# A decoder's second mixture of experts: shared tiles at both ends, row sends moved into the stage, weight casts on VectorE

## The edit

In the attention stage GpSimd no longer sends the last three half sequences (the second half of sequence 14, both of sequence 15): 12 indirect DMAs. The first half of sequence 14 is still sent there, but counted on another semaphore, which the stage's end does not wait for. The mixture stage's GpSimd program opens with those 12 sends, and the DMA queue waits for them before it loads any routed rows; the late expert weights are loaded ahead of that wait. The tile order becomes nine shared tiles, then routed tiles with one shared tile after every fourth pair, and four shared tiles at the end. The casts of the shared and the routed gate and up weights move from GpSimd to VectorE.

```diff
--- before.py
+++ after.py
@@ -935,6 +935,8 @@
         earg_ready, e_ready = sem("earg_ready"), sem("e_ready")
         hit_ready, pos_ready, pos_taken, dst_ready = sem("hit_ready"), sem("pos_ready"), sem("pos_taken"), sem("dst_ready")
         sent = sem("rows_sent")
+        if not masked:
+            st.last_sent = sem("last_rows_sent")
         gates_ready, picked = sem("gates_ready"), sem("experts_picked")
         d_steps = sem("dve_steps")
         counted, tiles_ready = sem("counted"), sem("tiles_ready")
@@ -1046,13 +1048,14 @@
                 pool_rstd(pool, st, var, rstd, n % U, varr, rstdr, epsr, n + 1)
 
             def slots_out(n, t, first):
+                landed = st.last_sent if n >= B - U else sent
                 pool.wait_ge(dst_ready, n + 1)
                 pool.sem_inc(st.pool_passed, 1)
                 for j in range(first, first + 2):
                     pool.indirect_dma_start(
                         out=st.xs1, out_offset=bass.IndirectOffsetOnAxis(ap=st.slot1[:, TB * n + t, j:j + 1], axis=0),
                         in_=st.rows1[:, TB * n + t, :], in_offset=None, bounds_check=DUMP1 - 1,
-                        oob_is_err=False).then_inc(sent, 16)
+                        oob_is_err=False).then_inc(landed, 16)
 
             if EARLY:
                 pool.memset(vp[:, :, :, :, DH:32], 0.0).then_inc(vp_preset, 1)
@@ -1072,6 +1075,8 @@
                 else:
                     at(p - 3, rstd_of)
                     at(p - 2, add_bias)
+                    if p >= B + 3:
+                        continue
                     at(p - 5, slots_out, 1, 0)
                     at(p + 1, low_queries)
                     at(p - 5, slots_out, 1, 2)
@@ -1079,7 +1084,7 @@
                     at(p + 1, low_keys)
                     at(p - 4, slots_out, 0, 2)
             if not masked:
-                pool.wait_ge(sent, 16 * TB * topk * B)
+                pool.wait_ge(sent, 16 * TB * topk * (B - U))
 
         @block.tensor
         def _(pe):
@@ -2454,7 +2459,10 @@
 
 def moe1_stage(nc, st, d, out):
 
-    ORDER = [None] + [r for k in range(E1 // 2) for r in (2 * k, 2 * k + 1, None)][:-1]
+    FIRST, REST, PACE = 9, 4, 4
+    ORDER = [None] * FIRST + [r for k in range(E1 // 2) for r in (2 * k, 2 * k + 1, None if k % PACE == PACE - 1 else -1)]
+    ORDER = [r for r in ORDER[:-1] if r != -1] + [None] * REST
+    assert ORDER.count(None) == B
     TILES = len(ORDER)
     TILE_OF = {r: n for n, r in enumerate(ORDER) if r is not None}
     SHARED_OF = {n: i for i, n in enumerate(n for n, r in enumerate(ORDER) if r is None)}
@@ -2537,10 +2545,9 @@
                 for k in range(2):
                     sp.dma_start(x[:, q % XP, k], rows[:, k]).then_inc(x_loaded[q % XP], 16)
 
-            load_rows(0)
-            load_rows(1)
             load_experts(sp, d, w_late, EARLY1, LATE, w_loaded)
-            for q in range(2, PAIRS):
+            sp.wait_ge(st.last_sent, 16 * TB * K1 * U)
+            for q in range(PAIRS):
                 load_rows(q)
             for r in range(E1 - YB, E1):
                 until_sent(sp, r)
@@ -2551,13 +2558,6 @@
 
         @block.gpsimd
         def _(pool):
-            def widen(r):
-                if r == EARLY1:
-                    pool.wait_ge(w_loaded, 16 * 3)
-                if r >= U:
-                    pool.wait_ge(gu_ready, TILE_OF[r - U] + 1)
-                pool.tensor_copy(w13[:, r % U], expert(r)[:, 0:2 * D]).then_inc(w13_ready, 1)
-
             def send(r):
                 pool.wait_ge(dest_ready, r // 2 + 1)
                 pool.wait_ge(y_ready, r + 1)
@@ -2568,13 +2568,18 @@
                         in_=y[:, r % YB, t, :], in_offset=None, bounds_check=N * K1 - 1,
                         oob_is_err=False).then_inc(y_sent[r % YB], 16)
 
-            pool.tensor_copy(w13s[:], st.w_early[:, EARLY1, 0:2 * D]).then_inc(w13s_ready, 1)
-            for r in range(U):
-                widen(r)
+            def last_rows(n, t):
+                for j in range(K1):
+                    pool.indirect_dma_start(
+                        out=st.xs1, out_offset=bass.IndirectOffsetOnAxis(ap=st.slot1[:, TB * n + t, j:j + 1], axis=0),
+                        in_=st.rows1[:, TB * n + t, :], in_offset=None, bounds_check=DUMP1 - 1,
+                        oob_is_err=False).then_inc(st.last_sent, 16)
+
+            for n, t in ((B - 2, 1), (B - 1, 0), (B - 1, 1)):
+                last_rows(n, t)
             for r in range(E1):
-                if r + U < E1:
-                    widen(r + U)
                 send(r)
+
             def rstd_of(g):
                 first, last = GROUPS[g][0], GROUPS[g][-1]
                 u = slice(first % W, last % W + 1)
@@ -2747,6 +2752,13 @@
                 dve.wait_ge(silu_ready, n + 1)
                 dve.tensor_tensor(h[:, n % U, :], sg[:, n % U, :], bank(GATE + n % U)[:, 1, :], ALU.mult).then_inc(h_ready, 1)
 
+            def widen(r):
+                if r == EARLY1:
+                    dve.wait_ge(w_loaded, 16 * 3)
+                if r >= U:
+                    dve.wait_ge(gu_ready, TILE_OF[r - U] + 1)
+                dve.tensor_copy(w13[:, r % U], expert(r)[:, 0:2 * D]).then_inc(w13_ready, 1)
+
             def add_shared(n):
                 i = SHARED_OF[n]
                 dve.wait_ge(down_done, n + 1)
@@ -2787,11 +2799,17 @@
                 dve.bn_aggr(var[:, u, 0, :], stats[:, u, 0, :])
                 dve.bn_aggr(var[:, u, 1, :], stats[:, u, 1, :]).then_inc(varr, 1)
 
+            dve.tensor_copy(w13s[:], st.w_early[:, EARLY1, 0:2 * D]).then_inc(w13s_ready, 1)
             for n in range(-2, TILES):
                 if n + 2 < TILES:
                     low(n + 2)
                 if 0 <= n + 1 < TILES:
                     hidden(n + 1)
+                if n == 0 - (FIRST == 1):
+                    for r in range(U):
+                        widen(r)
+                if n + 1 < TILES and ORDER[n + 1] is not None and ORDER[n + 1] + U < E1:
+                    widen(ORDER[n + 1] + U)
                 if n >= 0 and ORDER[n] is None:
                     add_shared(n)
                 if n + 1 < TILES and ORDER[n + 1] is not None and ORDER[n + 1] % 2 == 0:
```

## The computation

```python
x = _layernorm(x + _L1_xattn_ref(x, ctx_1024, ctx_1024, ...), axis=-1)
x = _layernorm(x + _L1_ffn_ref(x, gate_w, bias, W1, W3, W2, sw1, sw3, sw2), axis=-1)

def _L1_ffn_ref(x, gate_w, bias, W1, W3, W2, sw1, sw3, sw2):   # E = 32 experts, K = 4, capacity C = 256 rows
    scores = jax.nn.sigmoid(X @ gate_w.T)
    _, idx = jax.lax.top_k(scores + bias[None, :], K)
    w = take_along_axis(scores, idx); w = w / sum(w)
    pos = running count of the expert's earlier rows; valid = pos < C
    xe[eid, posc] = X rows                                # scatter to the experts
    h = silu(einsum('ecd,edi->eci', xe, W1)) * einsum('ecd,edi->eci', xe, W3)
    ye = einsum('eci,eid->ecd', h, W2)
    out = sum over the 4 picks of ye[eid, posc] * w       # gather back
    out = out + silu(X @ sw1.T) * (X @ sw3.T) @ sw2.T     # shared expert
```

## Where the time went without the edit

| what | value |
|---|---|
| median of 3 runs | 2682.08 us (2680.32 to 2689.19) |
| profiled execution, its own time | 2676.86 us |
| its span | 2675.2 us |
| TensorE / VectorE / ScalarE / GpSimd busy | 90% / 70% / 43% / 38% of the span |
| granted TensorE clock, 2440 to 2500 us (half of full speed is 1.2 GHz) | 0.60 |
| granted TensorE clock, 2500 to 2620 us | 1.00 |
| TensorE busy, 2440 to 2500 us | 22.6 of 60 us |
| DMA busy share, 2620 to 2640 us | 1.02 (412 GB/s) |

### Profiler output for the unedited kernel

How to read it: one execution, slowest core, us unless ns; L and a number is a source line. 1 busy time by engine, 2 the same in 40 slices (tenths; PEclk the granted TensorE clock), 3 DMA queues, 4 the chain that set the end, 5 groups by cost and what they waited for, 6 DMA issues and landing times. The chain is left out here.

```text
span 2675.2 us, 52316 instructions
## 1 busy us (share of the span) xinstructions
PE 2419.8 (90%) x18343; PEld 2029.3 (76%) x18343; DVE 1885.2 (70%) x5093; ACT 1137.1 (43%) x2096; POOL 1019.3 (38%) x1426
## 2 busy tenths in 40 slices
PE   3999998899999799999999999997896899996797
PEld 2887787566665599999999999996774666664692
DVE  6999994577777566667767677666674588886464
ACT  2656554455555422222222222222482566653562
POOL 3555554111111164316735345111112145554672
PEclk8999999899999899999999999998998999997899
DMA  3334101324321110012212202114002345320428
GB/s 115 104 112 147 61 1 24 84 69 120 82 64 49 64 65 32 30 42 99 74 36 69 79 28 74 34 31 144 24 1 67 77 116 134 84 73 2 139 86 320
DMA packets 164253, 204.45 MB, mean 76 GB/s; under 512 B 21060, under 2 KB 138351, under 8 KB 164081
## 3 DMA queue, kind: packets, MB, share of 16 engines
q1 hardware_dynamic: 134576, 155.45, 19.7%
q0 software_dynamic: 15648, 23.70, 2.7%
q10 hardware_dynamic: 13856, 23.07, 2.4%
HBM read 95.76 MB, written 75.45 MB: 64 GB/s over the span
## 5 line engine op out<-in xcount | busy, mean ns | idle before, releaser
L2026 PE MATMUL m_gu<-m_x_hi,m_w_hi 128*128 128x256 f32 x1632 | 460.7, 282 | 2.0 <-DVE m_x_lo L2088 2.0
L2026 PE MATMUL m_gu<-m_x_hi,m_w_lo 128*128 128x256 f32 x1632 | 456.3, 280 | 0.0
L2026 PE MATMUL m_gu<-m_x_lo,m_w_hi 128*128 128x256 f32 x1632 | 456.2, 280 | 0.0
L2058 ACT ACTIVATE m_sg<-m_gu 128x256 f32<-128x256 f32 x408 | 156.6, 384 | 649.4 <-PE m_gu L2026 649.4
L2107 DVE TENSOR_TENSOR m_h<-m_sg,m_gu 128x256 f32<-128x256 f32 x408 | 171.3, 420 | 239.8 <-ACT m_sg L2058 237.1
L1406 ACT ACTIVATE x_pt<-x_ps 128x1024 f32<-128x1024 f32 x256 | 261.9, 1023 | 174.7 <-PE x_ps L1144 169.4
L2026 PEld LDWEIGHTS m_gu<-m_x_hi,m_w_hi 128*128 128x128 f32 x1632 | 309.8, 190 | 4.6 <-DVE m_x_lo L2088 2.4
L2026 PEld LDWEIGHTS m_gu<-m_x_lo,m_w_hi 128*128 128x128 f32 x1632 | 308.0, 189 | 0.0
L2026 PEld LDWEIGHTS m_gu<-m_x_hi,m_w_lo 128*128 128x128 f32 x1632 | 307.9, 189 | 0.0
L1542 DVE CUSTOM_DVE_ANT_0 x_ps<-x_ps,c_mb 128x256 f32<-128x256 f32 x512 | 201.5, 455 | 95.6 <-PE x_ps L1144 95.5
L2013 PE MATMUL m_yp<-m_w_hi,m_h_hi 128*128 128x256 f32 x816 | 238.8, 293 | 6.7 <-DVE m_h_lo L2109 6.3
(11 more groups left out here) (365 smaller groups left out, 5512.0 us busy)
## 6 DMA issues: line engine op xcount, KB each, us to landing
yt<-zero SPq DMA_DIRECT2D x8, 2048.0 KB, 10.7
m_yr<-yt SPq DMA_DIRECT2D x16, 1024.0 KB, 16.8
x_qpack<-x_qh SPq DMA_DIRECT2D x124, 128.0 KB
x_kpack<-x_kh SPq DMA_DIRECT2D x124, 128.0 KB
m_x<-xs SPq DMA_DIRECT2D x36, 258.0 KB, 2.7
xs<-zero SPq DMA_DIRECT2D x8, 1072.0 KB, 5.8
m_x<-xs SPq DMA_DIRECT2D x32, 268.0 KB, 3.0
c_cx<-in_ctx SPq DMA_DIRECT2D x32, 256.0 KB, 3.3
```

The lines of the kernel that those rows point to most:

```text
L2026: ins = pe.matmul(gu[:, m % 4, n, :], wp[n][:, c, m * P:m * P + P], xp_[:, c, :], start=(c == 0 and k == 0), stop=(c == KC - 1 and k == 2))
L2058: act.activation(sg[:, m % 4, :], gu[:, m % 4, 0, :], ACT.Silu).then_inc(silu_ready, 1)
```

## Measured

| kernel | median | lowest to highest | runs |
|---|---|---|---|
| before | 2686.09 us | 2668.92 to 2697.96 | 10 |
| changed | 2647.34 us | 2635.96 to 2662.58 | 10 |

A forecast was written before the change was run, and what follows sets the result against it. GpSimd's sends were taken to bound the kernel between stages, TensorE inside the mixture, sends then DMA at the tail. The terms -15.3 - 9.5 + 1.5 + 1.5 = -21.8 us gave 2660 us, range 2651 to 2671.

The forecast's parts named there:

- Pace of the tiles: Inside the mixture: TensorE bounds at 2.37 us a tile, total tile work unchanged; VectorE's 32 casts cost 1.5 us in all.
- Barrier: Between attention and mixture: taking out twelve sends, 1.28 us each, starts the mixture 15.3 us earlier, near 2474.6 us.
- First routed rows: Mixture's start: rows delivered near 2496 us; nine shared tiles last until about then, so hardly a wait.
- Closing tiles: Mixture's end: four shared tiles behind the last routed one hide its sends and first gathers under 9.5 us of TensorE work.
- A cast on VectorE: In the mixture: each of 32 casts takes VectorE about 0.58 us, the time of a copy of that size.
- Keeps behind the shared tiles: At the tail: 7.03 us of keeps make sums begin some 3 us later; buffers hide half, costing 1.5 us.
- The strongest way to the other side: Casts delay each low part fully (18.6 us), half clock through nine opening tiles (about 14 us): 2693 us; slower, chance 0.04.

The follow-up runs named there:

- second comparison: The changed kernel as it is, timed again on the same chip beside the kernel before: 2651.34 us against 2681.27 us (ratio 0.9891).

## Looking back

### Why the prediction was right or wrong

The forecast was 2660 us, from a sum of 21.8 us; measured were 2647.34 us, below the range of 2651 to 2671 us, and in a second comparison 2651.34 us. The direction was right, and so was the mechanism at both ends of the stage; the mechanism between them, what sets the pace of the tiles, was wrong. The main cause of the outcome: the mixture now starts 0.57 us instead of 17.42 us after the last slots are known, 16.9 us of the 29.1 us by which the two traces differ from there to the end. With the sends alone put back into the attention the kernel took 2671.79 us, and its trace was 15.1 us longer than the changed kernel's. The second cause is the four closing shared tiles: with these alone moved to the opening the kernel took 2661.12 us, 8.8 us longer in the trace.

The sum was 7.3 us short of the traces' 29.1 us: 4.7 for the pace of the tiles, 1.6 for the barrier, 1.3 for the opening, less 0.2 at the tail. Taken from the 2682.08 us that the forecast started from, 29.1 us give 2653 us, which is inside the range; what put the first median below it lies ahead of the change or in the spread of the times (last point).

- **Pace of the tiles, forecast as unchanged but for 1.5 us lost to VectorE's casts: wrong in sign, the step that failed.** The prediction took 2.37 us as TensorE's own time for a tile and the total tile work as unchanged, and priced only what the casts would add where a cast, a search and a shared addition meet. But TensorE's own time is 2.27 us; the rest was a wait for the low part, at nearly every third tile (13 waits, 0.16 to 0.34 us each), because VectorE did a shared addition and a search for destinations in one turn there. The new order leaves three such places among the routed tiles, and 41 tiles took 3.2 us less than at the old pace. With the old order and only the search one tile earlier the kernel took 2678.14 us (2681.27 before), a difference within the spread; but three tiles took 6.81 instead of 7.12 us, and the trace was 4.4 us shorter. With the old order and only the casts moved it took 2682.46 us; three tiles stayed at 7.12 us and the trace was 0.3 us longer. The meetings that are left, now with a cast in them, cost about 0.3 us each, 1 us in all, so the 1.5 us were a fair price for what was asked; what wasn't asked is what the old order already paid.
- **Barrier, forecast 15.3 us, measured 16.9: mis-sized by 1.6.** It was counted as twelve sends 1.28 us apart. The wait for their landing and the start of the stage behind it went too: from the last send's start to TensorE's first product were 2.57 us before. The Trainium skill, "DMA: Bandwidth & Descriptors", section "Anatomy of one DMA — SWDGE (gpsimd) path", puts the fixed part of such a transfer at about 2.0 us, most of it the receipt of the write. The trace agrees: the row loads that wait for the last send are issued 2.11 us after it starts.
- **First routed rows, forecast to arrive with hardly a wait: right.** TensorE turned them without idle time, 4.4 us after their load was issued, with the nine shared tiles ahead of them.
- **Opening, not priced:** 1.3 us were gained between the first product and the third tile's gate product (8.5 against 9.75 us). Shared tiles need no loaded rows there; before, TensorE idled 2.50 us until the rows of the second tile had landed. That this idle time is the whole gain was not tested.
- **Closing tiles, forecast 9.5 us: right.** Four tiles fewer stand ahead of the gather, 9.5 us at the old pace of 2.37 us and 9.1 at the new one; moving these four alone cost 8.8 us.
- **A cast on VectorE, forecast at 0.58 us from a copy of that size:** it takes 0.42 us in most cases (up to 0.62). It isn't free: in the old order it pushed the addition behind it back by 0.35 us, and 0.32 us of that came back because the last step of the search then took 0.17 us, where beside GpSimd's casts it mostly took 0.43 to 0.62 us. The Trainium skill, "VectorE: DVE Perf Modes", section "Mode 2×_2P — use both read ports for one tensor", says that an operation with one source and with both ends in SBUF can yield two elements a cycle, and one with a PSUM operand can't. The trace agrees in direction: 0.42 us for this cast against 0.69 us for the subtraction over the same 512 numbers, which has two sources, one of them in PSUM. No run here tells the two reasons apart.
- **Keeps behind the shared tiles, forecast to cost 1.5 us: the size is near, the reason was wrong.** Behind the last routed tile 1.7 us were given back, but 1.4 of them lie ahead of the gather: GpSimd sends two halves of a tile in 2.56 us while TensorE needs 2.27 us for it, so with eight routed tiles in a row GpSimd falls behind, and the last sends come later. From gather to end the difference is 0.3 us, so the buffers hid the later start of the sums.
- **The strongest way to the other side** needed every cast to delay the low part in full, and half clock through all nine opening tiles. Neither happened: the routed tiles took 2.27 us with their casts but for the three places above, and the granted clock was 0.55 from 2486 to 2495 us, over the first two tiles, and 1.00 from then on. But it also looked at the wrong engine: with the new order and the same casts left on GpSimd the kernel took 2677.77 us (2681.97 before), 23.9 us longer in the trace than the changed one, since one cast and two sends take 3.4 us a tile there. So the casts moved alone bring nothing, and without moving them nearly nothing is left of the change.
- **The rest of the first median** (38.7 us between the medians, 29.1 us between the traces): the interval of the first comparison, 27 to 43 us, holds 29.1 us, and in the second the medians differ by 29.9 us. It is best put down to the part ahead of the change, though that was argued and not shown: two traces of the same changed kernel reach the last slots at 2486.05 and 2470.61 us. What sets the granted clock there was not tried.

### What to carry to other kernels

At a stage's end, look for an engine that only issues, behind data that is long ready, and give the next stage work that needs none of it, as long as issue and load take. Before independent work is moved out from between dependent items, count for each engine what one item then costs: GpSimd had room for its casts only as long as every third tile was a shared one. And when a short operation delays a pipeline, add up what an engine does in one turn, not its busy share. A pace read over several items may hold such a wait: here TensorE needed 2.27 of the 2.37 us a tile, and a change of order took most of the rest away.

### What the runs showed of the hardware that was not expected

The same code ahead of the change took up to 15.4 us more or less between two profiled executions; one 400 us stretch had a granted TensorE clock of 0.94 in one and 0.97 in another. VectorE's cast of 512 numbers from bf16 takes 0.42 us in most cases (up to 0.62), GpSimd's 0.63 us. VectorE's last step of the search, on 128x4 numbers, took 0.43 to 0.62 us in 13 of 16 pairs while GpSimd issued a DMA and went on to a cast, and each time it ended within 0.02 us of the cast's start; with the old order and no casts on GpSimd it took 0.17 us in all 16. Why was not tried.
